# Graph attention on 8 cores: f2 of graphs 3 to 7 as a row on every partition by two transfers through DRAM instead of four transpositions on TensorE

**Profile.** How to read it: one execution, slowest core, us unless ns; L and a number is a source line. 1 busy time by engine, 2 the same in 40 slices (tenths; PEclk the granted TensorE clock), 3 DMA queues, 4 the chain that set the end, 5 groups by cost and what they waited for, 6 DMA issues and landing times.

```text
span 152.6 us, 3856 instructions; the slowest of 8 cores (149.1 to 152.6 us)
## 1 busy us (share of the span) xinstructions
PE 143.1 (94%) x1237; PEld 129.5 (85%) x1237; DVE 125.4 (82%) x561; ACT 116.2 (76%) x413; POOL 87.4 (57%) x108
## 2 busy tenths in 40 slices
PE   5999996999999999899999999999999999999960
PEld 1347895998999999899999999999989998979940
DVE  1099379897779789974888779999999989999984
ACT  3064677997997879849674858799989999999900
POOL 0058178695345159389679995850345370685722
PEclk9999999999999999999999999999999999999998
DMA  4899995000000000000000000000000000010123
GB/s 49 254 278 310 292 320 206 10 0 0 4 2 0 0 4 0 2 2 4 0 0 0 4 0 2 0 4 0 0 2 6 0 0 4 33 40 2 38 70 103
DMA packets 3107, 7.81 MB, mean 51 GB/s; under 512 B 352, under 2 KB 1632, under 8 KB 2832
## 3 DMA queue, kind: packets, MB, share of 16 engines
q1 hardware_dynamic: 3024, 7.48, 15.1%
q10 hardware_dynamic: 64, 0.10, 1.1%
HBM read 6.53 MB, written 1.05 MB: 50 GB/s over the span
## 4 chain that ended last, share of the span: by engine, by line
PE 72%; DVE 10%; DMA 9%; SPq 3%; issue 1%; ACT 1%; DVEq 0%
DMA x_all<-w_out 9%; PE psum L571 8%; PE psum L722 5%; PE psum L583 5%; PE psum L586 4%; PE psum L587 4%; PE psum L713 4%; PE psum L684 3%; PE psum L743 3%; PE psum L688 2%; PE psum L687 2%; PE psum L539 2%; PE psum L560 2%; DVE tail L1056 2%; PE psum L543 2%; PE psum L542 2%
## 5 line engine op out<-in xcount | busy, mean ns | idle before, releaser
L1295 POOL TENSOR_TENSOR em_lo<-em_all,em_hi 128x512 fp32r<-128x512 f32 x16 | 20.6, 1290 | 18.8 <-DVE em_hi L1251 13.2
L1366 POOL TENSOR_TENSOR rstd<-ve,neg_half 128x1 f32<-128x1 f32 x24 | 13.0, 548 | 23.4 <-DVE ve L1140 20.2
L937 ACT ACTIVATE e_all<-e_all,nb 128x128 f32<-128x128 f32 x64 | 24.8, 398 | 0.3 <-DVE nb L976 0.3
L583 PE MATMUL psum<-wout_hi,em_lo 128*128 128x258 f32 x64 | 19.3, 302 | 0.0
L586 PE MATMUL psum<-wout_lo,em_hi 128*128 128x258 f32 x64 | 18.1, 283 | 0.0
L587 PE MATMUL psum<-wout_hi,em_hi 128*128 128x258 f32 x64 | 18.1, 282 | 0.0
L571 PE MATMUL psum<-p1t,wh 128*128 128x128 f32 x128 | 16.5, 277 | 0.0
L571 PEld LDWEIGHTS psum<-p1t,wh 128*128 128x128 f32 x128 | 15.5, 192 | 0.3
L976 DVE CUSTOM_DVE_ANT_0 e_all<-psum,mha_mask 128x128 f32<-128x128 f32 x64 | 14.5, 286 | 1.4 <-PE psum L713 1.2
L539 PE MATMUL psum<-w_hi,xt_lo 128*128 128x344 f32 x42 | 14.7, 350 | 0.5 <-DVE em_all L1115 0.5
L796 ACT ACTIVATE wh<-psum 128x344 f32<-128x344 f32 (+1 forms) x24 | 11.0, 474 | 5.0 <-PE psum L531 2.4
(11 more groups left out here) (187 smaller groups left out, 509.7 us busy)
## 6 DMA issues: line engine op xcount, KB each, us to landing
x_all<-w_out SPq DMA_DIRECT2D x1, 1024.0 KB, 13.5
xn<-x SPq DMA_DIRECT2D x1, 1024.0 KB, 16.7
out<-fin SPq DMA_DIRECT2D x8, 128.0 KB, 1.8
e_all<-early SPq DMA_DIRECT2D x2, 472.0 KB, 6.5
e_all<-w_ffn SPq DMA_DIRECT2D x1, 768.0 KB, 10.3
e_all<-w_attn SPq DMA_DIRECT2D x1, 768.0 KB, 11.8
xt<-x_late SPq DMA_DIRECT2D x1, 512.0 KB, 10.5
e_all<-early SPq DMA_DIRECT2D x1, 336.0 KB, 8.7
```

The source lines that it names most:

```text
L583: first = mm(dst, lo, wout_hi[:, t, :], start=(t == 0), stop=False)
L937: last = activation(e3[g % R_E3][:, i, :], e3[g % R_E3][:, i, :], ACT.Exp, scale=-1.0, bias=nb3[g][:, i:i + 1], accum_out=sum3[g][:, head: ...
L1295: return P.tensor_tensor(em_lo[g % R_EL][:, part, :], em[g % R_EM][:, part, :], em_hi[g % R_EL][:, part, :].bitcast(fp32), ALU.subtract)._ ...
L1366: return P.tensor_tensor(rstd[i][g][:, :], ve[i][g][:, :], neg_half[:, :], ALU.pow)._wait_ge(*after(pool, f"eps{i}", g))
```

**Old kernel.**

| | us |
|---|---|
| median of 3 runs | 153.17 (153.02 to 153.86) |
| the profiled execution, its own time | 154.4 |
| its span on the slowest core (core 6) | 152.6 |
| spans of all 8 cores | 149.1 to 152.6 |
| TensorE matmul busy | 143.1 (94%) |
| TensorE weight load busy | 129.5 (85%) |
| VectorE busy | 125.4 (82%) |
| ScalarE busy | 116.2 (76%) |
| GpSimd busy | 87.4 (57%) |

**Reference program.**

```python
def _gat_heads(x, adj, W, a):          # W: [H,F,O], a: [H,2O]
    Wh = einsum('bnf,hfo->bhno', x, W)
    f1 = einsum('bhno,ho->bhn', Wh, a[:, :O])
    f2 = einsum('bhno,ho->bhn', Wh, a[:, O:])
    e = f1[:, :, :, None] + f2[:, :, None, :]
    e = where(e > 0, e, 0.01 * e)
    e = where(adj > 0, e, -1e9)
    return einsum('bhnm,bhmo->bhno', softmax(e), Wh)

h = elu(_gat_heads(x, adj, W_heads, a_heads))      # 4 heads of 256
h = h.transpose(0, 2, 1, 3).reshape(B, N, 4 * 256)
out = elu(_gat_heads(h, adj, W_out[None], a_out[None])[:, 0])
y = relu(out @ w1 + b1) @ w2 + b2 + out
x = layernorm(x + layernorm(y) * ln_gamma + ln_beta)
# 8-head attention over the 128 nodes, masked by adj, then a projection
q, k, v = (split_heads(x @ W.T + b) for W, b in ((Wq, bq), (Wk, bk), (Wv, bv)))
attn = softmax(where(adj == 0, -inf, q @ k.T / sqrt(32)))
x = layernorm(x + (attn @ v) @ Wo.T + bo)
```

**Change tried.** For graphs 0 to 2 nothing changes in how f2 is spread. For graphs 3 to 7 `scores1` is gone. SyncE stores the four f2 columns of `wh` (128 partitions x 4 values, 2 KB) to DRAM, waits for that, and loads the 512 values as one row on each of the 128 partitions, broadcast, into the buffer `e1[g % 2]`, once `transpose_p1` of graph g-2 has read that buffer. `leaky1` waits for the load instead of `scores1`; it reads the row with a stride of 4 values from SBUF and writes to the PSUM tile `s1` as before. A place in TensorE's list, `hold_s1`, issues nothing and only says where the tile `s1` takes its bank. The order of the steps of all four compute engines and nearly all PSUM banks are new; the first places of each order are as they were. The lists of VectorE, ScalarE and GpSimd and most of `BANKS` are left out below.

```diff
     "tensor": [
         ("warm", (0,)),
-        ("features0", (1, 4, 10, 11, 28, 34, 59, 70)),
+        ("features0", (1, 4, 10, 11, 23, 37, 66, 74)),
         ("spread_a", (2, 3, 5, 8)),
-        ("features1", (6, 7, 9, 17, 21, 26, 72, 83)),
-        ("features2", (12, 15, 16, 19, 23, 31, 52, 71)),
+        ("features1", (6, 7, 9, 19, 21, 34, 73, 86)),
+        ("features2", (12, 15, 16, 17, 27, 31, 39, 56)),
         ("spread_ao", (13,)),
-        ("scores1", (14, 18, 20, 32, 33, 41, 61, 79)),
-        ("transpose_p1", (22, 27, 37, 44, 49, 58, 73, 91)),
-        ("values1b", (24, 29, 42, 47, 60, 81, 82, 98)),
-        ("values1a", (25, 30, 39, 46, 55, 62, 77, 105)),
+        ("scores1", (14, 18, 20)),
+        ("transpose_p1", (22, 28, 36, 45, 49, 65, 72, 88)),
+        ("values1a", (24, 32, 41, 47, 54, 75, 81, 95)),
+        ("values1b", (25, 33, 40, 52, 53, 71, 77, 96)),
+        ("hold_s1", (None, None, None, 26, 38, 42, 50, 68)),
+        ("colsum_w1", (29,)),
+        ("project_bv", (30,)),
         ("colsum", (35,)),
-        ("features_out_a", (36, 43, 48, 67, 84, 90, 97, 116)),
-        ("features_out_b", (38, 45, 51, 68, 89, 93, 101, 118)),
-        ("scores2", (40, 50, 64, 74, 94, 96, 111, 121)),
-        ("colsum_w1", (53,)),
-        ("transpose_p2", (54, 56, 76, 78, 99, 100, 117, 127)),
-        ("values2", (57, 63, 80, 85, 104, 103, 126, 129)),
-        ("transpose_gat", (65, 69, 88, 92, 109, 107, 133, 132)),
-        ("project_bv", (66,)),
-        ("ffn_up", (75, 95, 114, 136)),
-        ("ffn_down", (87, 86, 108, 110, 123, 125, 144, 145)),
-        ("transpose_x1", (106, 102, 122, 120, 138, 142, 160, 161)),
-        ("keys", (112, 135, 151, 169)),
-        ("queries", (113, 130, 152, 166)),
-        ("scores3", (115, 119, 137, 141, 156, 165, 173, 178)),
-        ("values3", (128, 124, 140, 148, 153, 175, 186, 187)),
-        ("transpose_p3b", (143, 131, 154, 157, 171, 176, 184, 189)),
-        ("transpose_p3a", (139, 134, 158, 155, 170, 172, 183, 191)),
-        ("broadcast_r3", (146, 147, 159, 163, 174, 181, 190, 192)),
-        ("attend3", (150, 149, 168, 167, 177, 179, 193, 194)),
-        ("out_projection", (164, 162, 180, 182, 185, 188, 195, 196)),
+        ("features_out_a", (43, 46, 55, 60, 83, 91, 100, 118)),
+        ("features_out_b", (44, 51, 57, 61, 85, 94, 103, 120)),
+        ("scores2", (48, 58, 62, 69, 89, 97, 109, 125)),
+        ("transpose_p2", (59, 63, 80, 76, 98, 101, 114, 130)),
+        ("values2", (64, 67, 87, 79, 102, 104, 117, 132)),
+        ("transpose_gat", (70, 78, 93, 84, 107, 110, 124, 134)),
+        ("ffn_up", (82, 99, 115, 137)),
+        ("ffn_down", (92, 90, 111, 108, 126, 123, 149, 146)),
+        ("transpose_x1", (106, 105, 127, 122, 144, 143, 161, 159)),
+        ("keys", (112, 136, 152, 165)),
+        ("queries", (113, 133, 150, 164)),
+        ("scores3", (116, 119, 138, 148, 154, 163, 169, 175)),
+        ("transpose_p3a", (121, 142, 155, 160, 168, 178, 187, 190)),
+        ("values3", (128, 129, 131, 141, 172, 167, 179, 186)),
+        ("transpose_p3b", (139, 135, 151, 158, 171, 174, 185, 189)),
+        ("broadcast_r3", (145, 140, 153, 166, 177, 182, 184, 192)),
+        ("attend3", (147, 157, 162, 170, 180, 181, 193, 194)),
+        ("out_projection", (156, 176, 173, 183, 188, 191, 195, 196)),
     ],
...
-    "s1": (4, 0, 6, 0, 3, 5, 2, 3),
+    "s1": (6, 0, 7, 3, 2, 2, 6, 2),
-    "p1t": (4, 1, 1, 6, 6, 5, 6, 6),
+    "p1t": (1, 5, 4, 3, 1, 4, 1, 5),
-    "wh2": (1, 5, 6, 5, 2, 2, 1, 5),
+    "wh2": (1, 2, 1, 3, 2, 5, 6, 3),
-    "h0": (3, 1, 1, 1, 3, 7, 7, 4),
+    "h0": (3, 1, 1, 6, 4, 3, 1, 1),
...
     "colsum_w1": ("c1",),
+    "hold_s1": ("s1",),
 }
 
 
@@ -230,6 +231,7 @@
 PLAIN = ((0, 0), (1, 0), (0, 1))
 LAST_FOLD = 7
 LAST_PLAIN = 6
+ROW_GRAPHS = 3
 EARLY = (((0,), (0,)), ((1,), (1,)), ((2, 3), ()), ((), (2,)))
 
 READER = {
@@ -247,9 +249,14 @@
     return [(step, i) for _, i, step in sorted(rows)]
 
 
+def issued(engine):
+
+    return [(step, i) for step, i in order(engine) if step != "hold_s1"]
+
+
 def step_places():
 
-    return {(step, i): (engine, n + 1) for engine in PROGRAM for n, (step, i) in enumerate(order(engine))}
+    return {(step, i): (engine, n + 1) for engine in PROGRAM for n, (step, i) in enumerate(issued(engine))}
 
 
 def tile_banks():
@@ -426,6 +433,9 @@
         def pair_tile(name, p):
             return tile(name, p).rearrange("p (t g n) -> p t g n", t=KT, g=2)
 
+        def f2_rows(g):
+            return e1[g % R_E1][:, :, :].rearrange("p h n -> p (h n)")
+
         def chunk(c):
             return slice(c * CW, min((c + 1) * CW, HF))
 
@@ -435,6 +445,8 @@
         s_early = [sem(f"load_early{i}") for i in range(len(EARLY))]
         s_store = [sem(f"out_stored{i}") for i in range(R_FIN)]
         s_chain = sem("row_ok_chain")
+        s_f2_out, s_f2_in = ([sem(f"{n}{g}") for g in range(ROW_GRAPHS, GRAPHS)] for n in ("f2_in_dram", "f2_rows"))
+        f2_dram = nc.dram_tensor("f2_dram", (GRAPHS - ROW_GRAPHS, N, GH), fp32, kind="Internal").ap()
         done = {engine: sem(engine + "_steps_done") for engine in PROGRAM}
         places = step_places()
 
@@ -463,7 +475,7 @@
             return column.unsqueeze(2).to_broadcast([128, column.shape[1], n])
 
         def run(engine, steps):
-            for step, i in order(engine):
+            for step, i in issued(engine):
                 steps[step](i).then_inc(done[engine], 1)
 
         block = ctx.enter_context(nc.Block())
@@ -485,6 +497,13 @@
                  *((f"features{c}", g) for g, c in PLAIN))
             sp.dma_start(ffn_in, w_ffn).then_inc(s_ffn, 16)
             sp.dma_start(attn_in, w_attn).then_inc(s_attn, 16)
+
+            for j, g in enumerate(range(ROW_GRAPHS, GRAPHS)):
+                sp.wait_ge(*after(sp, "wh_out2", g))
+                sp.dma_start(f2_dram[j], wh[g % R_WH][:, F2_AT:F2_AT + GH]).then_inc(s_f2_out[j], 16)
+                also(sp, ("transpose_p1", g - R_E1))
+                sp.wait_ge(s_f2_out[j], 16)
+                sp.dma_start(f2_rows(g), f2_dram[j].rearrange("m h -> (m h)").unsqueeze(0).to_broadcast([128, GH * N])).then_inc(s_f2_in[j], 16)
             for g in range(GRAPHS):
                 sp.wait_ge(*after(sp, "final_norm", g))
                 sp.dma_start(out[g], fin[g % R_FIN][:, :]).then_inc(s_store[g % R_FIN], 16)
@@ -801,11 +820,17 @@
 
             def leaky1(g):
                 e = tile("s1", g)
+                ready = after(act, "scores1", g) if g < ROW_GRAPHS else (s_f2_in[g - ROW_GRAPHS], 16)
+                if g >= ROW_GRAPHS:
+                    bank, before = banks["s1", g]
+                    if before is not None:
+                        also(act, before)
                 for h in range(GH):
-                    last = activation(e[:, h * N:(h + 1) * N], e[:, h * N:(h + 1) * N], ACT.Prelu,
+                    f2 = e[:, h * N:(h + 1) * N] if g < ROW_GRAPHS else f2_rows(g).rearrange("p (m h) -> p h m", h=GH)[:, h, :]
+                    last = activation(e[:, h * N:(h + 1) * N], f2, ACT.Prelu,
                                       bias=wh[g % R_WH][:, F1_AT + h:F1_AT + h + 1], alpha=LEAKY)
                     if h == 0:
-                        last._wait_ge(*after(act, "scores1", g))
+                        last._wait_ge(*ready)
                 return last
 
             def exp1(g):
```

More of the change, by code:

```diff
@@ L46 @@
         ("constants", (0,)),
-        ("x_lo", (1, None, None, None, None, None, 58)),
+        ("x_lo", (1, None, None, None, 13, None, None, 44)),
         ("a_hi", (2,)),
@@ L53 @@
         ("fold_hi", (10,)),
-        ("fold_lo", (11,)),
-        ("fold_w_out", (12, 13, 16, 17, 18, 23, 25, 27)),
-        ("masks", (14,)),
[6 rows of a table removed]
[L63 to L68, removed]
[6 rows of a table removed]
-        ("masks_late", (75,)),
-        ("gt_lo", (77, 84, 106, 117, 144, 151, 195, 193)),
-        ("bias_bo", (82,)),
@@ L78 @@
-        ("hid_out", (95,)),
[15 rows of a table removed]
-        ("rb_out", (220, None, None, 242, None, 269, 289)),
-        ("at_norm", (234, 224, 256, 255, 264, 271, 291, 293)),
-        ("v_out", (None, None, None, 225, None, None, 280)),
[4 rows of a table removed]
-        ("final_norm", (257, 258, 277, 286, 292, 303, 304, 305)),
-        ("p3t_out1", (None, None, None, None, 260, 263)),
+        ("masks", (11,)),
+        ("fold_lo", (12,)),
+        ("fold_w_out", (14, 16, 17, 22, 23, 27, 35, 36)),
[6 rows of a table added]
+        ("bias_bo", (31,)),
+        ("em_hib", (32, None, 58, None, 78)),
@@ new lines @@
+        ("wo_fold_sum", (37,)),
+        ("elu1a", (38, 42, 54, 61, 67, 96, 100, 129)),
+        ("em_hia", (39, 47, 59, None, None, 97)),
+        ("wo_fold_hi", (45,)),
+        ("wo_fold_lo", (46,)),
+        ("wo_out", (52, 60, 70, 80, 102, 119, 138, 170)),
+        ("masks_late", (57,)),
[5 rows of a table added]
+        ("gt_lo", (88, 94, 117, 118, 153, 148, 180, 195)),
[14 rows of a table added]
```

(60 more changed lines are left out.)

**Effect.** The kernel now needs 5.5% more time.

The changed kernel takes 162.23 us (median of 4 runs, 161.59 to 165.96) where the kernel before took 153.18 beside it. The ratio is 1.0548 with a 95% interval from 1.0494 to 1.0601: slower by 5.5%. One run, 165.96 us, was a slow one (cores 0 to 3 took 162.3 to 164.2 us, the others 157.8 to 159.3) and isn't in the ratio.

A forecast was written before the change was run, and what follows sets the result against it. The prediction took TensorE to bound the kernel behind its front: 153.2 us less 2.2 for removed transpositions gives 151.0 at best, plus 0.9 of new waits gives 151.9, between 150.2 and 154.6, with chances 0.54 faster, 0.25 within 0.5%, 0.21 slower.

The forecast's parts named there:

- TensorE bounds the kernel: Behind the front, TensorE is the bound: busy 58.17 of 60 us from 20 to 80, 59.84 of 60 from 80 to 140.
- 20 fewer transpositions: On TensorE, 5 of 8 groups of four f2 transpositions go, 0.44 us each: 2.2 us leave the bounding engine.
- the two transfers: Per graph, a small store at 2 us and a 256 KB broadcast load at 3, on idle DMA engines, should mostly hide.
- The nearest rows: Profile rows behind the transfer estimate: 128 KB stores landing in 1.8 us, a 256 KB broadcast in 13.6 among front loads.
- The 13 to 23 places: In TensorE's new order, places between transposing P of graph g-2 and of graph g, so the round trip should mostly hide.
- the strided source of `leaky1`: ScalarE keeps four operations per graph, 352 ns each in the median, now with a strided source; no cost given.
- The way to slower: Late rows, or longer bank holds and new order, starve TensorE 0.8 us per changed graph, 4 in all: about 155 us.
- the other suspicion: Longer bank holds and the new order starve TensorE; new orders and banks were also given 0.9 us of new waits.

**Why the prediction was wrong.**

It forecast 151.9 us, with 150.2 to 154.6 as the range and 0.21 for slower; the kernel takes 162.23 us against 153.18.

- **Right in the main: TensorE bounds the kernel, and 20 fewer transpositions were to free 2.2 us of it.** With the transfers left out and f2 read contiguously, the new orders take 151.95 us, a ratio of 0.9884 to the kernel before (0.9861 to 0.9906), which is 1.8 us less. That this meets the forecast 151.9 us is luck: it is the time of a kernel whose row costs nothing.
- **The step that failed: the two transfers were put at 2 and 3 us, and said to hide.** The load's 3 us were right for data that lies in DRAM: the same 256 KB broadcast from an input landed in 3.0 to 3.4 us. But here it reads a row whose store has just landed. For graph 6, whose load was issued about 0.1 us after that, it took 4.4 to 8.2 us on the eight cores, and 10.0 to 11.3 us passed from the issue of the store to the landing of the row, where 5 were forecast. The stores, too, took 1.4 to 5.8 us instead of 2. The nearest rows, a 128 KB store at 1.8 us and a broadcast from inputs, were no measure for many small writes followed at once by a read of the same bytes.
- **The main cause of the loss is that read of just-written DRAM.** With every store, wait and load kept, but the load reading an input, the kernel took 154.79 us; with the load reading the row that was stored one graph earlier, from the same DRAM tensor, 155.17 us; reading the row just stored, 162.23. So 7.1 to 7.4 of the 9 us come from what is read. The rest is small: the load itself 0.4 us (154.15 against 153.79 us without transfers) and the store with its wait 0.6 us (154.79 against 154.15). These differences are near the size of their intervals.
- **How a few us of landing become 7 us of time.** `leaky1` of graph 6 stands in ScalarE's fixed order. On core 0 it waited 4.06 us for the row; VectorE's mask of graph 6 waited for it, and with it all that VectorE's order lists behind, among it the norm of the second attention of graph 0, for which TensorE then ran dry for 4.03 us. In the 4.8 us behind that gap the mean granted clock was 0.64, so TensorE caught up at 1.2 GHz for part of it; one graph later came 2.06 us of idle time, in a stretch of 4.8 us with a mean clock of 0.76. From 20 to 80 us TensorE was idle 7.02 us instead of 1.83, and a mean clock of 0.94 there is worth another 3.6 us by estimate (0.06 x 60). With 2.2 us saved that comes to 6.6 us; the last matmuls of the slowest cores of the two profiled executions (core 0 after, core 6 before) end 6.8 us apart (154.4 and 147.6). That the sum closes so well owes something to the pair: on core 0 itself, idle for only 0.54 us in that stretch before, they end 10.3 us apart. The Trainium skill, "TensorE: Matmul & The Clock Gate", Part 1, has the idle engine at 1.2 GHz and the busy one at 2.4; the fall behind both gaps of core 0 agrees.
- **Slack counted in places of the list was no slack in us.** The 13 to 23 places between two `transpose_p1` were taken as room for the round trip. What counts is the time from the issue of the store to the moment at which ScalarE comes to `leaky1`: for graph 6 that was 7.0 us on core 0 (11.05 - 4.06) and 7.0 to 8.2 on all cores. SyncE's list took part of the room as well: it issued the store of graph 6 on core 0 1.2 us after `wh_out2` had written f2 (43.12 us), because the load of graph 5, listed ahead of it, was waiting for its buffer. The new orders do hide most of the wait, as the old ones with the same transfers took 185.9 us; they hide a round trip of 6.3 to 8.6 us nearly whole (graph 6, reading the older row: 155.17 us, and ScalarE waits 0.2 to 1.8 us in all for rows) but not one of 10.0 to 11.3.
- **A term that was left out: the stride.** The prediction named the strided source of `leaky1` and gave it no cost. With no transfers the strided read takes 153.79 us and the contiguous one 151.95: 1.8 us, about all that TensorE gained. The mean of one operation is 490 ns with the stride and 376 without, 2.3 us in all over 20 operations, in a stretch where ScalarE has 7 us of slack (busy 52.84 of the 60 us from 20 to 80, measured with the store left out and the load reading an input). How 2.3 us of ScalarE's time become 1.8 us of the kernel's isn't shown. The stride of 4 float32 values is 16 bytes. The Trainium skill, "SBUF — State Buffer", section "Door 1: The DMA port swizzle", says that SBUF is read in lines of 16 bytes and that each access that goes to a new line pays; here every value does, and the measured 114 ns per 128 values agree with that in sign. The same passage puts the stride that is still free at 4 float32 values; the measurement at just this stride says otherwise, and it decides.
- **The way to slower was named, but too small.** Rows that land late and starve TensorE were given as the strongest way to slower, at 0.8 us per graph, and 155 us. On core 0 it was mainly two late rows (ScalarE waited 4.06 and 1.80 us), not five, that cost about 7 us, and they cost more than their wait because of the clock. The new orders and banks, the other suspicion, are not slow: without transfers they are level with the old ones, ratio 1.0006 (0.9984 to 1.0027), stride included.

What stays open is what in the memory makes the fresh row slow to read. The runs show only that it isn't the tensor and isn't the pattern of the load. Two observations would have to fit. For graph 6 the load took longer where the store had taken less (2.7 and 8.2 us on core 0, 5.6 and 4.4 on core 7), so that the two together took nearly the same on all cores. And a fresh row isn't always slow: with the old orders and the same transfers, loads issued at once behind their store took 3.0 to 7.5 us. That all 8 cores do this was not varied. A longer pause before the load was not tried either, and the changed kernel doesn't settle whether one would help: the load of graph 5 on core 0, issued about 3.4 us after its store had landed, took 3.0 us, but that of graph 7, which had to wait for its buffer and was issued 2.6 us after its store had landed, took 5.3, and the same on core 5, 3.4 us after, 4.7. Graph 7's load also took up to 4.9 us when it read an input, so for it the fresh row may be only part of the cause.

**What to carry to other kernels.**

A relayout through DRAM costs a store, a completion and a read of fresh data, one after another: take it as 10 us or more (10.0 to 11.3 here for the row that mattered) until a trace shows less, and not as the sum of two landings of transfers that stand alone. Find the instruction that waits for it in its engine's in-order list, and count in us how much independent work is listed ahead of it there; look as well at what else is listed behind it, on that engine and on those that follow, as here TensorE ran dry for another graph's norm; a wait that drains a saturated TensorE can be paid again in its clock, as here. And lay the data out in the transfer so that the reading engine, if it has little slack, reads it contiguously.

**What the runs showed of the hardware.**

- A broadcast load of 2 KB to 128 partitions landed in 3.0 to 3.4 us from an input with no store ahead of it (with a store ahead of it mostly in 3.0 to 4.9, once in 7.7), in 3.0 to 4.2 us (graphs 6 and 7) from an internal DRAM tensor whose row had landed 6 us or more earlier, and in 4.4 to 8.2 us (graph 6) from one whose store had landed 0.1 us before. The Trainium skill, "HBM Reference", section "Latency", has 0.2 us on average and 2 us at high load for one access; no run here shows a single access, and the extra 1 to 5 us are those of a whole load of 128 packets.
- A store of only 2 KB, 16 bytes from each of 128 partitions, took 1.4 to 5.8 us to land, in 35 of the 40 cases longer than the 128 KB stores of the output (1.7 us in the median).
- ScalarE reading 128 float32 values from SBUF with a stride of 16 bytes took 490 ns in the mean, contiguously 376 ns, as much as from PSUM in the other 12 operations of the same line (375 ns).
